# Passage from attention to experts: loads, moments, gate product, weight turns and token rows rearranged

**Trace summary.** One profiled execution on the slowest core, in us unless ns is written; L12 is line 12 of the kernel. 1 busy time (PEld: TensorE's weight loads), 2 busy tenths in 40 slices (PEclk: granted clock), 3 DMA queues, 4 the chain that ended last, 5 costly groups with the idle time before them and its releaser, 6 DMA issues. The chain is left out here.

```text
span 1346.9 us, 32212 instructions
## 1 busy us (share of the span) xinstructions
PE 1207.2 (90%) x8286; PEld 844.4 (63%) x8287; DVE 1029.5 (76%) x2800; ACT 714.2 (53%) x1485; POOL 615.6 (46%) x806
## 2 busy tenths in 40 slices
PE   3699999999999999999995697999999999999995
PEld 2477777777877777878774454445555555555552
DVE  4588888888788887888886347878888777777774
ACT  1776776777767767767773534442223333333332
POOL 2255555565555555555652011777513334334433
PEclk9899999999999999999997898999999999999998
DMA  6567778668677687776775734336733333333332
GB/s 175 167 236 273 258 249 289 240 247 297 238 270 266 240 288 249 263 276 239 268 277 179 246 125 145 124 128 205 206 62 56 57 55 55 55 55 55 55 58 28
DMA packets 109147, 244.16 MB, mean 181 GB/s; under 512 B 25176, under 2 KB 68960, under 8 KB 100672
## 3 DMA queue, kind: packets, MB, share of 16 engines
q1 hardware_dynamic: 91136, 210.18, 46.9%
q0 software_dynamic: 17984, 33.67, 11.5%
HBM read 128.62 MB, written 115.18 MB: 181 GB/s over the span
## 5 line engine op out<-in xcount | busy, mean ns | idle before, releaser
L1495 PE MATMUL ph<-W,xT 128*128 (+1 forms) x824 | 390.5, 597 | 0.0
L396 ACT ACTIVATE S<-S,low 128x128 f32<-128x128 f32 (+3 forms) x515 | 288.9, 561 | 172.5 <-DVE low L507 165.2
L514 DVE COPY PT<-pT 128x512 f32<-128x512 f32 (+1 forms) x352 | 224.9, 639 | 84.1 <-PE pT L680 79.6
L507 DVE CUSTOM_DVE_ANT_0 S<-pK,R 128x128 f32<-128x128 f32 (+3 forms) x516 | 242.3, 479 | 5.7 <-PE pK L672 3.6
L672 PE MATMUL pK<-kz,qz 128*128 128x128 f32 (+3 forms) x516 | 198.8, 391 | 23.7 <-DVE low L507 23.7
L680 PE MATMUL pT<-ident,S 128*128 128x128 f32 x1280 | 203.1, 278 | 7.2 <-ACT S L396 3.7
L1044 POOL DMA_INDIRECT out_dram<-y,add_idx x71 | 116.3, 1638 | 204.1 <-DMA out_dram<-y,add_idx 130.4
L1495 PEld LDWEIGHTS ph<-W,xT 128*128 128x128 f32 x824 | 141.9, 192 | 100.9 <-issue 100.9
L390 ACT ACTIVATE E<-pE 128x512 f32<-128x512 f32 (+1 forms) x364 | 198.6, 547 | 7.5 <-PE pE L666 4.6
L1210 DVE TENSOR_TENSOR u<-ph,B 128x512 f32<-128x512 f32 x206 | 140.4, 688 | 65.6 <-PE ph L1495 58.1
L680 PEld LDWEIGHTS pT<-ident,S 128*128 128x128 f32 x1280 | 145.7, 141 | 36.3 <-issue 19.8
(11 more groups left out here) (168 smaller groups left out, 1833.4 us busy)
## 6 DMA issues: line engine op xcount, KB each, us to landing
rel<-E SPq DMA_DIRECT2D x33, 1024.0 KB, 4.8
R<-rel SPq DMA_DIRECT2D x33, 1024.0 KB, 6.0
rel<-E SPq DMA_DIRECT2D x33, 768.0 KB, 4.0
R<-rel SPq DMA_DIRECT2D x33, 768.0 KB, 6.6
rel<-E SPq DMA_DIRECT2D x33, 512.0 KB, 3.2
R<-rel SPq DMA_DIRECT2D x33, 512.0 KB, 4.8
scratch<-in_L_ffn_w_dram SPq DMA_DIRECT2D x40, 256.0 KB, 3.7
xrow<-slot_rows SPq DMA_DIRECT2D x71, 128.0 KB, 2.0
```

The source lines that it names most:

```text
L396: nc.scalar.activation(s, s, ACT.Exp, bias=low[i][:, h:h + 1], scale=-1.0).then_inc(expd, 1)
L507: nc.vector.tensor_tensor_reduce(out=S[i][:, h, :], in0=pK[h % 2][:, 0:WIDTH[i]], in1=R[i][:, h, :], scale=-SCALE, scalar=-MASKED, op0=ALU ...
L514: nc.vector.tensor_copy(PT[n % 2][:, h:h + len(hs), 0:i + 1, :], place(n, h)[:, 0:len(hs) * (i + 1), :].rearrange("p (h j) q -> p h j q", ...
L1495: return nc.tensor.matmul(ph[k][:], xT[k][:, c, :], W13[:, e, c, at:at + F2], start=(c == 0), stop=(c == KD - 1))
```

**Timings so far.**

| what | value |
|---|---|
| measured time, median of 3 | 1354.52 us (1350.31 to 1356.43) |
| profiled execution, its own time | 1348.66 us |
| profiled execution, span | 1346.9 us |
| mean granted TensorE clock | 0.978 |
| TensorE busy | 1207.2 us (90%) |
| VectorE busy | 1029.5 us (76%) |
| ScalarE busy | 714.2 us (53%) |
| GpSimd busy | 615.6 us (46%) |
| moved by DMA | 244.16 MB, mean 181 GB/s |

**Task.**

```python
x: (8, 512, 256) float32; ctx: (8, 512, 256); 16 heads of 16; 8 experts, top 2; F = 256

x = x + tanh(g_xattn) * attention(layernorm(x), ctx, ctx)      # causal, with relative positions (skew of q @ Er.T)

def ffn(x):                                                    # on layernorm(x), tokens xt: (4096, 256)
    logits = xt @ gate_w.T
    scores = softmax(logits)
    idx = top_k(scores + gate_b, 2)[1]
    cw = weights of the two chosen experts, from scores
    h1 = einsum('td,efd->etf', xt, w1) + b1[:, None, :]
    h3 = einsum('td,efd->etf', xt, w3) + b3[:, None, :]
    y  = einsum('etf,edf->etd', swiglu(h1 * h3), w2) + b2[:, None, :]
    routed = einsum('te,etd->td', cw, y)
    shared = swiglu((xt @ sw1.T + sb1) * (xt @ sw3.T + sb3)) @ sw2.T + sb2
    return routed + shared

x = x + tanh(g_ffn) * ffn(layernorm(x))
# swiglu(h): g = min(h[::2], 7), l = clip(h[1::2], -7, 7); g * sigmoid(1.702 * g) * (l + 1)
```

**Patch.**

- The gate's operands, the constants and the shared weights' five pieces are loaded during attention, once its own weights are turned. The scratch memory holds the attention's weights first.
- The moments of the second layer norm are taken in the attention loop, for the tiles of the batch before, at the end of each unit of the third stage; the last batch's four tiles remain for the passage.
- The attention's context rows share memory with its normalized rows, so the next batch's context is loaded in the seventh unit, not in the first.
- The gate product takes the turned tokens as the stationary operand and gives logits by token. The copy of the logits and the turn back are gone.
- The weights of experts 0 to 3 are turned between the turns and gate products of the groups, not ahead of them.
- The turned rows of all 32 tiles stay on chip (in the memory of the experts' first biases), and the shared steps read them. The store of the normalized rows, their loads, and the transposes and copies of the shared steps are gone. The shared steps are unrolled on TensorE.
- The experts' biases are loaded in eighths, each after the shared steps that read its memory, between the stores of the output.

```diff
-        w_in = sb("w_in", [P, 3, KD, D])
-        er_in = sb("er_in", [P, TB, P // DH, DH])
+        n_w = 3 * KD * D
+        w_in = t.scratch[:, 0:n_w].rearrange("p (n k d) -> p n k d", n=3, k=KD)
+        er_in = t.scratch[:, n_w:n_w + TB * P].rearrange("p (t r d) -> p t r d", t=TB, d=DH)
...
+        ctx_in = xn
...
                 if u < LEAD - 1:
                     load(0, u)
+            sp.wait_ge(misc, PRE_NUMBER["er"])
+            sp.dma_start(t.consts[:], t.c_table).then_inc(t.const_in, 16)
+            sp.dma_start(t.gate_in[:], t.gate_w).then_inc(t.gate_in_done, 16)
+            sp.dma_start(t.gate_b[:], t.gate_b_dram.rearrange("(a n) -> a n", a=1).broadcast_to([P, EXPERTS])).then_inc(t.gate_in_done, 16)
+            for q in range(PIECES):
+                w, r = (t.sw1, t.sw3, t.sw2)[q // 2], q % 2 * KD * P
+                sp.dma_start(t.scratch[:, q * KD * D:(q + 1) * KD * D].rearrange("p (c d) -> p c d", c=KD),
+                             w[r:r + KD * P, :].rearrange("(c p) d -> p c d", p=P)).then_inc(t.piece_in[q], 16)
             with sp.Fori(0, BATCH) as b:
                 for n in range(UNITS):
-                    if n == 0:
-                        sp.wait_ge(misc, PER * b + PRE)
+                    if n == TB + 2:
+                        sp.wait_ge(misc, number(b, 1, 0, "xnT1"))
                         sp.dma_start(ctx_in[:], t.ctx_dram[(b + 1) % BATCH].rearrange("(t p) d -> p t d", p=P)).then_inc(ctx_loaded, 16)
                     store(b, n + LEAD)
                     load(b, n + LEAD - 1)
@@ -476,6 +490,17 @@
...
+
+            def moments_after(b, i):
+
+                tile = (TB * b + TILES - TB + i) % TILES
+                nc.vector.bn_stats(stats2[:], X[:, bass.ds(tile, 1), :].rearrange("p t d -> p (t d)")).then_inc(ln2_sums, 1)
+                dve.wait_ge(ln2_sums, TB * b + i + 1)
+                dve.sem_inc(hold, 1)
+                nc.vector.bn_aggr(mean_var4[:, i, :], stats2[:]).then_inc(ln2_four, 1)
+                if i == TB - 1:
+                    dve.wait_ge(ln2_four, TB * b + TB)
+                    nc.vector.tensor_copy(t.mean_var2[:, bass.ds((TB * b + TILES - TB) % TILES, TB), :], mean_var4[:]).then_inc(t.ln2_stats, 1)
...
                     dve.wait_ge(av, ended(b, n - 1))
                     if c == 0:
                         normalize((TB * b + TB + i) % TILES, i)
+                    if c == 2:
+                        if i == 0:
+                            dve.wait_ge(x_done, finished(b, 0))
+                        moments_after(b, i)
...
-        spare_b = B13[:, 0:EXPERTS, :].rearrange("p e f -> p (e f)")
-        xn = [spare_b[:, (3 + i) * 1024:(4 + i) * 1024].rearrange("p (t d) -> p t d", t=GROUP) for i in range(2)]
-        xnT = [spare_b[:, (5 + i) * 1024:(6 + i) * 1024].rearrange("p (t k n) -> p t k n", t=GROUP, k=KD) for i in range(2)]
-        by_expert = [spare_b[0:EXPERTS, 7 * 1024 + i * 512:7 * 1024 + (i + 1) * 512] for i in range(2)]
+        xnT = B13[:, 0:EXPERTS, :].rearrange("p e (t k n) -> p (e t) k n", k=KD, n=P)
+        spare_b = B2[:, 0:EXPERTS, :].rearrange("p e d -> p (e d)")
+        flat_u = u[:].rearrange("p a f -> p (a f)")
+        xn = [flat_u.rearrange("p (t d) -> p t d", t=GROUP),
+              ring[:].rearrange("p r c -> p (r c)")[:, 0:GROUP * D].rearrange("p (t d) -> p t d", t=GROUP)]
...
-        expo, score, biased, mark, first, second, pos, pos2, ended = tables(
-            spare_b[:, 0:3 * 1024], *[by_token] * 8, (ROUTED, EXPERTS - 1))
+        expo, score, biased, mark, first, second, pos, pos2 = tables(
+            spare_b, *[by_token] * 8)
+        (ended,) = tables(flat_u, (ROUTED, EXPERTS - 1))
...
         @block.sync
         def _(sp):
-            def load_piece(q, w1, w3, w2):
-
-                w, r = (w1, w3, w2)[q // 2], q % 2 * KD * P
-                sp.dma_start(piece[q], w[r:r + KD * P, :].rearrange("(c p) d -> p c d", p=P)).then_inc(piece_in[q], 16)
-
-            sp.dma_start(consts[:], t.c_table).then_inc(const_in, 16)
-            sp.dma_start(gate_in[:], t.gate_w).then_inc(gate_in_done, 16)
-            sp.dma_start(gate_b[:], row(t.gate_b, EXPERTS)).then_inc(gate_in_done, 16)
-            for q in range(PIECES):
-                load_piece(q, t.sw1, t.sw3, t.sw2)
+            sp.dma_start(B13[:, SHARED, 0:F2], row(t.sb1, F2)).then_inc(bias_in, 16)
+            sp.dma_start(B13[:, SHARED, F2:], row(t.sb3, F2)).then_inc(bias_in, 16)
+            sp.dma_start(B2[:, SHARED, :], row(t.sb2, D)).then_inc(bias_in, 16)
             with sp.Fori(0, EXPERTS) as e:
                 for q in range(PIECES):
                     sp.wait_ge(w_mm, PIECES * e + q + 1)
@@ -965,36 +974,25 @@
                     rows = t.w2.shape[1] if q == 4 else F2
                     src = w[bass.ds(rows * e + q % 2 * KD * P * (q < 4), KD * P), :]
                     sp.dma_start(piece[q], src.rearrange("(c p) d -> p c d", p=P)).then_inc(piece_in[q], 16)
-            sp.dma_start(B13[:, SHARED, 0:F2], row(t.sb1, F2)).then_inc(bias_in, 16)
-            sp.dma_start(B13[:, SHARED, F2:], row(t.sb3, F2)).then_inc(bias_in, 16)
-            sp.dma_start(B2[:, SHARED, :], row(t.sb2, D)).then_inc(bias_in, 16)
-            stored_all(sp)
-            for s in range(2):
-                sp.dma_start(xrow[s][:], xn_rows[P * s:P * s + P, :]).then_inc(x_in[s], 16)
-
-            def load(s, src, at):
-
-                sp.wait_ge(xt_mm, s + 1)
-                return sp.dma_start(xrow[at][:], src[:, 0:D])
-
-            with sp.Fori(0, TILES // 2 - 1) as j:
-                for k in range(2):
-                    load(2 * j + k, xn_rows[bass.ds(2 * P * j + P * (k + 2), P), :], k).then_inc(x_in[k], 16)
             for r in range(GROUP):
                 sp.wait_ge(ring_used[r], 16 * TOP_K * TILES // GROUP)
             sp.wait_ge(padded, 16 * PADS)
             info = slot_rows[0:DUMP, D:ROW].rearrange("(t p) c -> p t c", p=P)
             with nc.allow_non_contiguous_dma("a slot's weights and token are nine words"):
                 sp.dma_start(slot_info[:], info).then_inc(info_in, 16)
-            for s in (TILES - 2, TILES - 1):
-                n = s + 2 - TILES
-                load(s, slot_rows[P * n:P * n + P, :], s % 2).then_inc(x_in[s % 2], 16)
-            with sp.Fori(TILES // 2, LOOPED // 2) as j:
+            for n in range(2):
+                sp.dma_start(xrow[n][:], slot_rows[P * n:P * n + P, 0:D]).then_inc(x_in[n], 16)
+
+            def load(n, rows, at):
+
+                sp.wait_ge(xt_mm, n - 1)
+                sp.dma_start(xrow[at][:], rows[:, 0:D]).then_inc(x_in[at], 16)
+
+            with sp.Fori(1, ROUTED // 2) as j:
                 for k in range(2):
-                    load(2 * j + k, slot_rows[bass.ds(2 * P * j + P * (k + 2 - TILES), P), :], k).then_inc(x_in[k], 16)
-            for s in range(LOOPED, STEPS - 2):
-                n = s + 2 - TILES
-                load(s, slot_rows[P * n:P * n + P, :], s % 2).then_inc(x_in[s % 2], 16)
+                    load(2 * j + k, slot_rows[bass.ds(2 * P * j + P * k, P), :], k)
+            for n in range(ROUTED // 2 * 2, ROUTED):
+                load(n, slot_rows[P * n:P * n + P, :], n % 2)
...
-            with pool.Fori(0, TILES // GROUP // 2) as j:
-                for i in range(2):
-                    pool.wait_ge(xn2_done, GROUP * (2 * j + i + 1))
-                    pool.sem_inc(hold, 1)
-                    rows = xn_rows[bass.ds(GROUP * P * 2 * j + GROUP * P * i, GROUP * P), :]
-                    nc.gpsimd.dma_start(rows.rearrange("(r p) d -> p r d", p=P), xn[i]).then_inc(xn_stored[i], 16)
             pool.wait_ge(placed, 1)
...
-            with pool.Fori(0, EXPERTS) as e:
-                for dst, src in ((B13[:, e, 0:F2], t.b1), (B13[:, e, F2:], t.b3), (B2[:, e, :], t.b2)):
-                    nc.gpsimd.dma_start(dst, src[bass.ds(e, 1), :].broadcast_to([P, src.shape[1]])).then_inc(bias_rest, 16)
             pool.wait_ge(pad_ready, 2)
             for k in range(PADS):
                 nc.gpsimd.indirect_dma_start(slot_rows[:], bass.IndirectOffsetOnAxis(pad_idx[:, k:k + 1], axis=0),
                                              pad_row[:], None).then_inc(padded, 16)
             with pool.Fori(0, TILES // GROUP) as j:
+                pool.wait_ge(h3_mm, GROUP * j + GROUP)
+                pool.sem_inc(hold, 1)
+                for dst, src in ((B13[:, j, 0:F2], t.b1), (B13[:, j, F2:], t.b3), (B2[:, j, :], t.b2)):
+                    nc.gpsimd.dma_start(dst, src[bass.ds(j, 1), :].broadcast_to([P, src.shape[1]])).then_inc(bias_rest, 16)
                 pool.wait_ge(x_sum, GROUP * j + GROUP)
                 pool.sem_inc(hold, 1)
                 nc.gpsimd.dma_start(out_tiles[:, bass.ds(GROUP * j, GROUP), :], X[:, bass.ds(GROUP * j, GROUP), :]).then_inc(stored, 16)
...
+            def copy_pair(j):
 
                 act.wait_ge(x4_mm, 2 * j + 2)
```

(197 more changed lines are left out.)

6 lines of the change are left out of this document (removed).

**Effect.** Run time went up by 1.4%.

| | before | after |
|---|---|---|
| measured, median of 4 | 1352.41 us (1349.05 to 1356.43) | 1370.05 us (1366.63 to 1376.73) |
| profiled execution, its own time | 1348.66 us | 1376.73 us |
| profiled execution, span | 1346.9 us | 1375.1 us |
| mean granted TensorE clock | 0.978 | 0.954 |

The ratio after to before is 1.0144, with a 95% interval of 1.0116 to 1.0172: the change made the kernel slower.

What follows compares the result with a forecast made beforehand. The prediction took a serial path from attention's end to the first shared step (weight loads, turns, groups, routing) as what the change shortens. 26 + 3 - 5 - 2 = 22 us off 1354.5 gave 1332 us, between 1319 and 1345.

Steps and rivals of the forecast that it cites:

- theory A: Assumed after the measurement: VectorE's attention loop no longer stays in instruction memory; its start is loaded again each turn.
- I count 5 us lost: Attention loop: moments of 28 tiles cost near 12 us, VectorE waits 84 us there, so 5 us lost.
- 26 + 3 - 2: Behind attention: shared steps start 26 us earlier, fewer transposes save 3 us, late biases cost 2 us.
- The rival in the prediction: Attention: TensorE-VectorE coupling makes moments, early loads, late context cost over 25 us; groups gain 15; about 1364 us; slower: 0.04.
- the shared steps start 26 us earlier: Passage after attention: groups end near 781 us, not 803 (22 us); 4 us more from shared rows on chip.
- VectorE's 4 us wait for shared rows: Behind routing: VectorE's 4.2 us wait for rows from DRAM goes, as they are on chip; 4 us gained.
- The biases before the first routed step, 2 to 3 us: Before the first routed step: last eighth of biases loads only after the last shared step's products, costing 2 to 3 us.
- 3 - 2 = 1 us: Shared steps: those saving two transposes each give 3 us in all; the late bias load costs 2 us.

Runs made afterwards that it cites:

- the first experiment: The kernel before, with 20 empty instructions (semaphore increments) added inside VectorE's loop over the batches: 1393.34 us, ratio 1.0308.
- the fourth: The kernel before, its loop unchanged at 431 instructions, with 24 empty instructions on VectorE ahead of it: 1375.52 us, ratio 1.0178.
- experiment 2: The changed kernel, nothing left out, with 80 empty instructions on VectorE ahead of the loop: 1332.85 us, ratio 0.9854 as measured.
- experiments 2 and 3: The latter: the changed kernel with the second layer norm's moments of all 32 tiles taken in the passage again: 1333.31 us, ratio 0.9868.

**Why the prediction was wrong.**

**The main cause.** The change added 18 instructions to VectorE's loop over the batches, which had 431, and with 449 at that place, as theory A has it, the loop no longer stayed in the memory that holds the engine's instructions (no row shows this memory itself). At seven turns of the loop VectorE stood still for 5.0 to 5.3 us ahead of its first operation, with ScalarE and TensorE behind it, and each turn brought five transfers of 8 KB on q14, the instruction queue, where 600 us of attention before had one. A batch took 88.7 us and not 82.4. With 80 empty instructions ahead of the same loop, which only move it, the gaps vanish, a batch takes 83.2 us, and the whole changed kernel takes 1332.9 us instead of 1370.1. With 20 empty instructions in the old kernel's loop, and nothing else, that kernel goes from 1352.3 to 1393.3 us.

**The step that failed: "I count 5 us lost" in attention.** It priced the moments that move into the attention loop by their busy time and by the 84 us that VectorE stands idle there. That part was right in size: without the gaps the moments cost 0.8 us per batch, 6 us in all. What it left out is what the instructions themselves take, by theory A room in that memory. The loss in attention was 49.7 us in the profiled execution: 5.5 us per batch from the gaps and what follows them (88.7 - 83.2), and 0.8 from the moments. Behind attention the kernel gained 21.5 us, against the 27 that the sum's terms there gave (26 + 3 - 2), but a loss ten times the counted one met it. In the profiled execution with 80 empty instructions ahead of the loop, which has no gaps, the part behind attention was 30.0 us shorter than before (584.8 us for 614.8): there the gain of 27 was about right.

**The rival in the prediction named the wrong mechanism.** It had over 25 us lost in attention by close coupling of the engines, early loads and the late context, and 1364 us in all; that this lies near the measured 1370.1 is luck. With the moments taken behind attention again and all the loads left where the change put them (1333.3 us), a batch took 82.4 us, the value before: the loads cost nothing there. Coupling turned the gaps into lost time (behind the one shown above ScalarE had waited 4.82 us and TensorE 4.73), but did not make them.

**The passage: the shared steps start 26 us earlier.** They started 20 us earlier, counted from the end of attention (97.5 to 77.3 us). The groups of tiles began as early as estimated, 10.6 us after attention's end (9 were counted), but the logits were ready 17.5 us earlier and not 22, although VectorE's wait between the two parts also shrank, from 3.40 to 0.75 us. The estimate let the groups and the experts' transposes run at full rate. In the trace, from 784 us, the columns being us, busy us (x instructions) of PE, PEld, DVE, ACT and POOL, PEclk, DMA share, GB/s:

```profile
784.00:818.00 34.00, 28.76 (x137) 28.36 (x137) 12.79 (x40) 12.08 (x20) 0.00 (x0) 0.55 0.43 113
818.00:836.00 18.00, 17.96 (x158) 17.54 (x159) 5.90 (x14) 9.16 (x16) 0.00 (x0) 0.98 0.54 168
```

TensorE had a granted clock of 0.55 for 34 us (0.51 from 791 to 818 us), and one group's gate product took 3.4 us there; at 0.98 it took 1.9. Ahead of this TensorE had waited at the end of attention (the clock was 0.50 from 780 to 784 us) and again for 5.24 us ahead of the first group. The stretch from the first group to the logits took 43 us against the 37 estimated. In the execution with 80 empty instructions ahead it took 36, and there the low clock ended sooner behind the same wait of 5.24 us:

```profile
758.00:770.00 12.00, 11.26 (x54) 11.27 (x55) 6.20 (x17) 3.59 (x6) 0.00 (x0) 0.50 0.28 91
770.00:796.00 26.00, 25.94 (x231) 25.24 (x231) 10.16 (x24) 13.05 (x24) 0.00 (x0) 1.00 0.55 175
```

The shared steps then started 28.5 us earlier than before (97.5 to 69.0 us). So the slow clock accounts for this miss; why it lasted 26 us in one execution and 12 in the other is open.

**VectorE's 4 us wait for shared rows.** It shrank from 4.20 to 1.48 us, and to 0.36 in the execution with 80 empty instructions ahead: rows kept on chip take the loads off this path, but a wait for TensorE stays.

**The biases before the first routed step, 2 to 3 us.** The wait is there, 3.67 us:

```profile
1020.62 0.75 DVE L1195 TENSOR_TENSOR scratch<-expert_of,consts 128x568 f32<-128x568 f32 x1 [3.67 <-DMA B<-in_L_ffn_b_dram]
```

The load of the last biases, counted at 2 to 3 us, is what VectorE waited for. From the first shared to the first routed operation it took 164.6 us, against 166.2 before. The shared steps that lost their transposes therefore gave back more than this wait: about 1.5 us net, where 3 - 2 = 1 us was counted.

**How the memory is used.** This is an inference, and all six kernels fit it: blocks of about 8 KB (0.43 MB in 52 transfers), taken as 128 instructions each, four of them held. That 128 is an estimate that the spacing of the transfers bears out. Within one turn of the changed kernel the third to fifth of them start at 261.2, 283.3 and 309.2 us, 24.0 us apart on average; apart from its gap of about 5.2 us the turn takes 83.5 us for 449 instructions, which makes 129 per transfer. The same reckoning gives 129 for the first experiment (255.3, 276.3 and 302.9 us) and 127 for the fourth (247.3, 269.9 and 295.9 us). It takes VectorE's instructions as evenly spread over the turn. Four held is what fits 431 instructions that stay at one place and bring five transfers per turn at another. A loop that touches four blocks stays, one that touches five is loaded anew at each turn, all five blocks. Since 431 instructions stayed and 449 did not at the same place, the loop starts 64 to 81 instructions into a block; 80 further on it starts at 16 to 33, and 449 stay; 24 further on, behind 24 empty instructions in the old kernel (1375.5 us, seven gaps), it starts at 88 to 105, and 431 do not stay. These two were foretold from the first two, the second in its gaps and transfers though not in its time. The 8 KB is the size of a transfer; how many instructions a block holds, and how many blocks the memory, was not read directly.

**What the change is worth without the gaps.** 1332.9 us with the loop moved (its additions to X begin 9 us later than in the changed kernel, behind the 80 empty instructions), or 1333.3 us with the moments left in the passage: 19 to 20 us under the kernel before. The rebuilt passage is a gain; where its by-product lay in the code was a larger loss.

**What to carry to other kernels.**

Before work is moved into a large loop, count the instructions of each engine's loop body and not only its busy time. Here nine operations per batch (four statistics, four that combine them, one copy) brought nine more with them, of waits, address computations and semaphore increments. If a gap for which the profile names no releaser ("issue") comes at the head of every turn, and the instruction queue has transfers in step with it, shift the loop by some instructions or shorten it, before anything else is blamed. An empty slot on an engine tells what its work costs, not what its code costs: here 6 us in attention for the work, and 37 us in all for where the code lay (1370.05 against 1332.85 us).

**What was not expected of the hardware.**

- The kernel before took 1352.3 us, and 1375.52 us with 24 empty instructions ahead of VectorE's loop (experiment 4); the changed kernel took 1370.05 us, and 1332.85 us with 80 of them there (experiment 2). The loop itself was the same within each pair.
- At each of seven turns of the loop VectorE stood still for 5.0 to 5.3 us in the changed kernel, for 4.9 to 5.1 us in experiment 1, and for only 3.1 to 3.7 us in experiment 4, with the same five q14 transfers per turn (29, 30 and 29 from 188 to 700 us). The cause of this difference is open.
- In attention the mean granted clock of TensorE went from 1.00 to 0.97 (200 to 600 us) with the gaps; it was 0.96 and 0.98 in experiments 1 and 4, which have them too, and 1.00 in experiments 2 and 3, which have none. In the changed kernel it stood at 0.50 for 3 to 7 us near the end of each gap, as here at the one that ends at 245.6 us:

```profile
235.00:239.00 4.00, 4.00 (x55) 3.80 (x55) 2.93 (x11) 2.49 (x6) 1.23 (x3) 1.00 1.00 308
246.00:252.00 6.00, 5.31 (x22) 4.47 (x26) 4.83 (x17) 3.42 (x7) 0.63 (x1) 0.50 0.35 121
253.00:330.00 77.00, 71.18 (x715) 60.13 (x717) 65.05 (x194) 55.81 (x112) 40.20 (x57) 1.00 0.72 251
```

  So a gap costs more than its own length: over the span the mean of the score product rose from 391 to 397 ns. It was 397 ns in experiments 1 and 4 as well, and 391 ns in 2 and 3.
